# Pool rows of the quiet batches: gathered into spare buffers and added by GpSimd, in place of an accumulating gather

## The chip, the cores and the metric

One core of one Trainium2 chip. The metric is the device time of one execution, in microseconds (us), of the whole program: one launch, all inputs in the chip's memory, the result written back to it.

## What is computed

The input `x` is 64 batches of 512 tokens of 512 numbers. Two residual blocks follow one another:

```python
x = x + tanh(g_xattn) * xattn(layernorm(x), ctx, ...)
x = x + tanh(g_ffn) * ffn(layernorm(x), ...)
```

The first block takes the normalised tokens through a 512x512 matrix and adds one row of a pooled context to each token. The context of a batch has 77 patches of 1024 numbers; its rows are normalised, the first 512 columns are scanned over the patches with a fixed decay (a recurrence, here a product with a 77x77 matrix), and token `s` gets the pooled row `plug[s]`, an index that follows from the patch lengths:

```python
h = rmsnorm(embeds, g_res) @ W_in + b_in
_, s = associative_scan(comb, (a_b, u), axis=1)
plug = clip(cumsum(boundary_mask, axis=1) - 1, 0, plen - 1)
return s[arange(bsz)[:, None], plug] + h
```

The second block is a mixture of 8 experts. Each token chooses two by its router's logits, and each expert takes at most 1024 tokens, in the order in which they come, so that the later tokens of a full expert are left as they are:

```python
tok, slot = nonzero(top_ids == e, size=CAPACITY, fill_value=(N, 0))
y = (xin @ W[e]) * silu(xin @ V[e]) @ W_out[e]
out = out.at[tok].add(y * w)
```

## The kernel before, in words

The program has two blocks one after the other: `mix` (the first residual block and the routing) and `experts`. All engines meet between them. In `mix` a batch of 512 tokens is four tiles of 128 tokens (`TPB = 4`); buffers with four copies (`GROUP = 4`) hold batch `b` in copy `k = b % 4`: the input `x_in`, the context `c_in`, the result `x1`, and `rows`, which holds normalised tokens for the experts' lists.

The first 16 batches are routed: beside the first residual block, their tokens are normalised a second time into `rows`, scored, and written into the experts' lists. By then every expert is full, and a flag says so. The remaining 48 batches (16 to 63) are *quiet*: only the first block is computed. This document is about them. All engines follow orders written out by hand, and semaphores join them.

One quiet batch, by engine and line of the kernel before:

- SyncE loads `x_in` (1 MB, line 367) and `c_in` (308 KB, line 368) four batches ahead, once `x1` of batch `b` is computed and its copy of `x_in` is free.
- VectorE takes the statistics of batch b+2 (line 837) and from them `spread`; GpSimd makes `scale` of it (`root`, a power, line 456); VectorE makes `shift` of that at the start of the next batch (line 853), and after it the normalised context `patch` (line 858). ScalarE makes `patch_hi` (line 705), GpSimd `patch_lo`, the rest (`lo_patch`, line 460).
- ScalarE normalises a tile into `xn` (line 711); TensorE turns it (line 553); ScalarE and VectorE split it into `xt_hi` and `xt_lo` (lines 717, 873); TensorE multiplies in three passes (lines 579 to 581); VectorE adds `x_in` and writes `x1` (line 880), which raises `x1_ready`.
- Before the last tile of batch `b` TensorE computes the pooled context of batch b+1 (`depool`, lines 565 to 567), which waits for `patch_lo` (b+1). ScalarE scales it by the gate into `gated_pool` (line 790, shown as `early` in the rows, whose memory it uses). SyncE stores that to `pool_dram` (line 414).
- From batch 17 on (`FIRST_GATHERED`) GpSimd then adds the pooled rows: for each tile an indirect DMA reads 128 rows of `pool_dram` by the indices `plug_rows` and adds them to the tile of `x1` in SBUF (line 513, shown as `x<-pool_dram`). Batch 16 and those before it use a product with a one-hot matrix instead.
- SyncE waits until all four have landed (`added`) and stores `x1` (line 427).

The order of SyncE in a batch is: pool store of b+1, wait for `x1_ready`, load of b+4, wait for the gathers of `b`, store of `x1` of `b`. The order of GpSimd is: `patch_lo` (b+1), `scale` (b+2), the four gathers of `b`, each after its tile's `x1_ready`.

`experts` gathers each expert's rows of `x1` by plain indirect DMAs (line 1235, tile `acc`), which in this document serve for comparison.

Of the kernel before, what the change touches and what calls it, by code (L numbers as in the profile page):

```python
# [22 lines left out]
ALU = mybir.AluOpType  # L23
# [3 lines left out]
P = 128  # L27
BATCH, SEQ, D = 64, 512, 512
TOKENS = BATCH * SEQ
PATCHES, D_CTX = 77, 1024  # L30
# [4 lines left out]
TPB = SEQ // P  # L35
# [3 lines left out]
GROUP = 4  # L39
# [5 lines left out]
DMA = 16  # L45
# [11 lines left out]
def hold(eng, sem, count, passed):  # L57

    eng.wait_ge(sem, count)
    eng.sem_inc(passed)  # L60
# [48 lines left out]
def mix(nc, io, x1_dram, tokens_dram, shared):  # L109

    MARKS = 13
    with ExitStack() as ctx:
        def sb(name, shape, dt=F32):
            return ctx.enter_context(nc.sbuf_tensor(name, shape, dt))
# [4 lines left out]
        def sem(name):  # L119
            return ctx.enter_context(nc.semaphore(name))  # L120
# [34 lines left out]
        x1 = [sb(f"x1_{i}", [P, TPB, D]) for i in range(GROUP)]  # L155
# [14 lines left out]
        plug_rows = sb("plug_rows", [P, 2, 2 * BATCH], I32)  # L170
# [14 lines left out]
        rows = [sb(f"rows{i}", [P, TPB, ROW]) for i in range(GROUP)]  # L185
# [44 lines left out]
        x1_stored = shared.x1_stored  # L230
# [23 lines left out]
        x1_ready = sem("x1_ready")  # L254
# [10 lines left out]
        plug_rows_ready = sem("plug_rows_ready")  # L265
        gated_ready = sem("gated_ready")
        gated_stored = [sem(f"gated_stored{i}") for i in range(2)]
        added = [sem(f"added{i}") for i in range(GROUP)]
        passed = sem("passed_mix")

        r_stats_done = sem("r_stats_done")
# [16 lines left out]
        entered = [sem(f"entered{i}") for i in range(GROUP)]  # L288
# [6 lines left out]
        pool_dram = [nc.dram_tensor(f"pool_dram{i}", [PATCHES, D], F32, kind="Internal").ap() for i in range(GROUP)]  # L295
# [12 lines left out]
        ROUTED = 4  # L308
        FIRST_GATHERED = GROUP * ROUTED + 1
        FLAGS = 1  # L310
        ENTRIES = TOP_K * TPB * DMA
# [6 lines left out]
        def stored_of(b):  # L318

            return DMA * ((b - FIRST_GATHERED) // 2 + 1)  # L320

        def added_of(b):

            return TPB * DMA * ((b - FIRST_GATHERED) // GROUP + 1)

# [36 lines left out]
        with nc.Block() as block:  # L362

            @block.sync
            def _(eng):
                def load(b, k):
                    eng.dma_start(x_in[k][:], io["x"][b].rearrange("(t p) d -> p t d", p=P)).then_inc(batch_loaded[k], DMA)
                    eng.dma_start(c_in[k][:], io["ctx"][b]).then_inc(batch_loaded[k], DMA)
# [42 lines left out]
                def store_gated(b):  # L411

                    eng.wait_ge(gated_ready, b - FIRST_GATHERED + 1)
                    eng.dma_start(pool_dram[b % GROUP], gated_pool[b % 2]).then_inc(gated_stored[b % 2], DMA)

                def gathered_batch(b, k):
                    row_tiles = x1_dram[b].rearrange("(t p) d -> p t d", p=P)
                    if b + 1 < BATCH:
                        store_gated(b + 1)
                    eng.wait_ge(x1_ready, TPB * (b + 1))  # L420
                    if b + GROUP < BATCH:
                        load(b + GROUP, k)
                    if b >= FIRST_GATHERED:
                        eng.wait_ge(added[k], added_of(b))
                    halves_of_last = (slice(0, TPB - 1), slice(TPB - 1, TPB)) if b == BATCH - 1 else (slice(0, TPB),)
                    for own in halves_of_last:
                        eng.dma_start(row_tiles[:, own], x1[k][:, own]).then_inc(x1_stored[k], DMA)

                def load_first_quarter():
                    eng.wait_ge(w_lo_ready, KC)  # L430
# [20 lines left out]
            def _(eng):  # L451
# [6 lines left out]
                def lo_patch(row, k):  # L458
                    eng.wait_ge(patch_hi_ready, row + 1)
                    eng.tensor_tensor(patch_lo[k % 2][:], patch[k % 2][:], patch_hi[k % 2][:].bitcast(F32), ALU.subtract).then_inc(patch_lo_ready, 1)  # L460
# [30 lines left out]
                def turn(g, routing, last):  # L491
# [12 lines left out]
                    if routing and judged(g):  # L504
                        hold(eng, flag_ready, g - ROUTED + 2, passed)

                def add_gathered(b, k):

                    hold(eng, gated_stored[b % 2], stored_of(b), passed)
                    for t in range(TPB):  # L510
                        hold(eng, x1_ready, TPB * b + t + 1, passed)
                        column = t // 2 * BATCH + b
                        eng.indirect_dma_start(  # L513
                            x1[k][:, t, :], None, pool_dram[k], bass.IndirectOffsetOnAxis(plug_rows[:, t % 2, column:column + 1], 0),
                            bounds_check=PATCHES - 1, oob_is_err=True, compute_op=ALU.add).then_inc(added[k], DMA)

                def quiet_batch(b, k):
                    if b == FIRST_GATHERED:
                        hold(eng, plug_rows_ready, 1, passed)
                    if b + 1 < BATCH:  # L520
                        lo_patch(b + 1, (k + 1) % GROUP)
                    if b + 2 < BATCH:
                        root(b + 2, (k + 2) % GROUP)
                    if b >= FIRST_GATHERED:
                        add_gathered(b, k)

                def after(b, k):
# [3 lines left out]
                def fill_lists():  # L531
# [8 lines left out]
                    eng.wait_ge(blanked, DMA * EXPERTS * ET)  # L540

                turns(eng, turn, quiet_batch, after, fill_lists)
                eng.drain()

# [943 lines left out]
```

## Time and profile before

| | |
|---|---|
| median of 3 runs | 2189.18 us (2182.61 to 2192.19) |
| the profiled execution | 2189.74 us |
| its span, first to last instruction | 2187.9 us |
| TensorE busy | 2089.7 us, 96% of the span |
| VectorE / ScalarE / GpSimd busy | 1125.6 / 837.0 / 726.3 us |
| mean granted TensorE clock | 0.98 of full speed |
| moved by the DMA queues | 334.14 MB |

Times in rows are microseconds from the span's start, unless marked ns. PE is TensorE, DVE VectorE, ACT ScalarE, POOL GpSimd, SP SyncE. A row of the timeline gives an instruction's start, its duration, engine, line, what it writes and reads, and in brackets how long the engine had been idle and what ended that. An engine's idle time costs nothing unless another waits for it. A DMA's time to landing runs from the start of its issue to the semaphore's last count.

### The profile page before, as it was taken

The page shows a single profiled execution, that of the slowest core. Times are in us where ns is not written, and L with a number is a line of the kernel's source. Part 1 is how long each engine was busy: PE and PEld are TensorE (multiplying, and loading weights), DVE is VectorE, ACT ScalarE, POOL GpSimd, SP SyncE. Part 2 cuts the span into 40 slices and gives each one's busy share as a digit, 9 for nine tenths or more (in the row PEclk, how much of TensorE's full clock was granted, in tenths as well). Part 3 has the DMA queues.
Part 4 walks back from the last instruction along what each step waited for, and adds up shares of the span by engine and source line. Part 5 has one row for each costly group of instructions (what it writes and reads, how often), then busy time and mean ns, then how long its engine had stood idle before and what let it go on. Part 6 is the DMA issues. An engine that isn't in the chain of part 4 may idle for free. (4 is left out here: it accounts for less than half of the span.)

```text
span 2187.9 us, 29704 instructions
## 1 busy us (share of the span) xinstructions
PE 2089.7 (96%) x10087; PEld 1720.8 (79%) x10087; DVE 1125.6 (51%) x2497; ACT 837.0 (38%) x1353; POOL 726.3 (33%) x579
## 2 busy tenths in 40 slices
PE   5999999999999999898889999999999999999998
PEld 4888888877777777777668888888888888888887
DVE  7888787666666666666443243333424334243331
ACT  3556565544444444444333131231313223132230
POOL 2155555655565556656500301102011020210202
PEclk8999999999999999999989999999999999999999
DMA  4466643899999989999851422224222232332301
GB/s 141 138 217 212 235 142 115 221 241 238 247 236 234 246 224 251 238 233 243 214 168 56 136 90 92 91 64 138 77 96 86 77 125 77 101 105 63 122 22 58
DMA packets 189228, 334.14 MB, mean 153 GB/s; under 512 B 26480, under 2 KB 61300, under 8 KB 189111
## 3 DMA queue, kind: packets, MB, share of 16 engines
q1 hardware_dynamic: 140428, 231.03, 33.6%
q0 software_dynamic: 45632, 99.92, 19.7%
q10 hardware_dynamic: 3051, 1.73, 0.3%
q8 instruction: 61, 1.00, 0.2%
q14 instruction: 56, 0.46, 0.1%
HBM read 224.20 MB, written 119.05 MB: 157 GB/s over the span
## 5 line engine op out<-in xcount | busy, mean ns | idle before, releaser
L579 PE MATMUL ps_o<-w_hi,xt_hi 128*128 128x512 f32 x1024 | 430.4, 420 | 0.0
L581 PE MATMUL ps_o<-w_hi,xt_lo 128*128 128x512 f32 x1024 | 409.3, 400 | 0.0
L580 PE MATMUL ps_o<-w_lo,xt_hi 128*128 128x512 f32 x1024 | 407.4, 398 | 0.0
L1240 POOL DMA_INDIRECT out_x<-new,this_ids x64 | 68.4, 1069 | 873.1 <-DVE new L1443 873.1
L513 POOL DMA_INDIRECT x<-pool_dram,plug_rows x188 | 304.3, 1619 | 58.2 <-issue 50.1
L717 ACT ACTIVATE xt_hi<-ps_t 128x512 fp32r<-128x512 f32 x256 | 151.9, 593 | 353.2 <-PE ps_t L553 353.2
L880 DVE SCALAR_TENSOR_TENSOR x<-ps_o,gate,x_in 128x512 f32<-128x512 f32 x256 | 191.1, 747 | 145.0 <-PE ps_o L581 116.5
L1432 DVE TENSOR_TENSOR prod<-ps_a,silu 128x512 f32<-128x512 f32 x128 | 88.5, 692 | 301.8 <-PE ps_a L1283 280.0
L581 PEld LDWEIGHTS ps_o<-w_hi,xt_lo 128*128 128x128 f32 x1024 | 196.6, 192 | 45.0
L579 PEld LDWEIGHTS ps_o<-w_hi,xt_hi 128*128 128x128 f32 x1024 | 197.4, 193 | 36.5
L580 PEld LDWEIGHTS ps_o<-w_lo,xt_hi 128*128 128x128 f32 x1024 | 198.0, 193 | 35.2
L1374 ACT ACTIVATE h_hi<-prod 128x512 fp32r<-128x512 f32 x128 | 80.9, 632 | 370.2 <-DVE prod L1432 370.2
L873 DVE TENSOR_TENSOR xt_lo<-ps_t,xt_hi 128x512 fp32r<-128x512 f32 x256 | 176.8, 691 | 80.5 <-ACT xt_hi L717 74.9
L837 DVE BATCH_NORM_STATS2 tile_stats<-x_in 128x6 f32<-128x512 f32 x256 | 174.7, 685 | 82.4 <-DMA c_in<-in_ctx 82.4
L456 POOL TENSOR_TENSOR scale<-spread,half 128x5 f32<-128x5 f32 x64 | 77.8, 1216 | 389.8 <-DVE spread L848 389.8
L711 ACT ACTIVATE xn<-x_in,shift,scale 128x512 f32<-128x512 f32 x256 | 206.1, 806 | 1.8 <-DVE shift L853 1.8
L553 PE MATMUL ps_t<-eye,xn 128*128 128x128 f32 x1024 | 158.2, 278 | 49.9 <-ACT xn L711 48.1
L1281 PE MATMUL ps_y<-o_hi,h_hi 128*128 128x512 f32 x512 | 205.0, 400 | 0.0
L1281 PE MATMUL ps_g<-t_hi,wv_hi 128*128 128x512 f32 x512 | 200.0, 391 | 1.5 <-DVE t_lo L1394 1.5
L1283 PE MATMUL ps_y<-o_hi,h_lo 128*128 128x512 f32 x512 | 200.1, 391 | 0.0
L553 PEld LDWEIGHTS ps_t<-eye,xn 128*128 128x128 f32 x1024 | 127.5, 143 | 92.2 <-ACT xn L711 60.1
L1282 PE MATMUL ps_g<-t_lo,wv_hi 128*128 128x512 f32 x512 | 199.8, 390 | 0.0
(136 smaller groups left out, 3667.4 us busy)
## 6 DMA issues: line engine op xcount, KB each, us to landing
x_in<-in_x SPq DMA_DIRECT2D x64, 1024.0 KB
out_x<-x SPq DMA_DIRECT2D x63, 1024.0 KB, 6.6
c_in<-in_ctx SPq DMA_DIRECT2D x64, 308.0 KB
tok<-tokens_dram SPq DMA_DIRECT2D x64, 256.0 KB, 2.8
o_raw<-in_W_out SPq DMA_DIRECT2D x64, 256.0 KB, 4.4
weights<-in_W SPq DMA_DIRECT2D x16, 512.0 KB, 3.8
weights<-in_V SPq DMA_DIRECT2D x16, 512.0 KB, 5.5
wv_raw<-in_W SPq DMA_DIRECT2D x16, 512.0 KB, 4.0
```

The source lines that it names most:

```text
L513: eng.indirect_dma_start(x1[k][:, t, :], None, pool_dram[k], bass.IndirectOffsetOnAxis(plug_rows[:, t % 2, column:column + 1], 0), bounds_ ...
L553: mm = eng.transpose(ps_t[j][:, c * P:(c + 1) * P], xn[j][:, c * P:(c + 1) * P], eye[:])
L579: eng.matmul(ps_o[j][:], xt_hi[j][:, own], w_hi[:, c, :], start=c == 0, stop=False)
L580: eng.matmul(ps_o[j][:], xt_hi[j][:, own], w_lo[:, c, :], start=False, stop=False)
L581: mm = eng.matmul(ps_o[j][:], xt_lo[j][:, own], w_hi[:, c, :], start=False, stop=last and c == KC - 1)
L711: eng.activation(xn[t % 2][:], x_in[k][:, t, :], ACT.Identity, bias=shift[k % 2][:, t:t + 1], scale=scale[k % 2][:, t:t + 1]).then_inc(nor ...
L837: eng.bn_stats(tile_stats[k % 2][:, t, :], x_in[k][:, t, :]).then_inc(stats_done, 1)
L873: eng.tensor_tensor(xt_lo[j][:], ps_t[j][:], xt_hi[j][:].bitcast(F32), ALU.subtract).then_inc(lo_ready, 1)
L880: eng.scalar_tensor_tensor(x1[k][:, t, :], ps_o[t % 2][:], gate[:], x_in[k][:, t, :], ALU.mult, ALU.add).then_inc(x1_ready, 1)
L1281: eng.matmul(out, s_hi, m_hi, start=first, stop=False)
L1282: eng.matmul(out, s_hi, m_lo, start=False, stop=False)
L1283: return eng.matmul(out, s_lo, m_hi, start=False, stop=last)
```

## The change

In the quiet batches from 17 on, the indirect DMAs no longer add: they copy the pooled rows into `rows[k]`, whose normalised tokens no longer matter once routing has ended (GpSimd first waits until the last list entries were sent from it). GpSimd adds `rows[k]` to `x1[k]` with four `tensor_tensor` instructions one batch later. SyncE stores batch b-1's `x1` after those adds (`summed`), between the pool store of b+1 and the wait for `x1_ready` of `b`. The bounds check of the gathers now drops an index out of range where it raised an error before; none is. Only the last batch is gathered and added in its own turn.

```diff
-        added = [sem(f"added{i}") for i in range(GROUP)]
+        gathered = [sem(f"gathered{i}") for i in range(GROUP)]
+        summed = sem("summed")
...
+                def store_summed(b, k):
+
+                    row_tiles = x1_dram[b].rearrange("(t p) d -> p t d", p=P)
+                    if b == BATCH - 1:
+                        eng.wait_ge(summed, TPB * (b - FIRST_GATHERED + 1) - 1)
+                        eng.dma_start(row_tiles[:, 0:TPB - 1], x1[k][:, 0:TPB - 1]).then_inc(x1_stored[k], DMA)
+                        eng.wait_ge(summed, TPB * (b - FIRST_GATHERED + 1))
+                        eng.dma_start(row_tiles[:, TPB - 1:], x1[k][:, TPB - 1:]).then_inc(x1_stored[k], DMA)
+                    else:
+                        if b >= FIRST_GATHERED:
+                            eng.wait_ge(summed, TPB * (b - FIRST_GATHERED + 1))
+                        eng.dma_start(row_tiles, x1[k][:]).then_inc(x1_stored[k], DMA)
+
                 def gathered_batch(b, k):
-                    row_tiles = x1_dram[b].rearrange("(t p) d -> p t d", p=P)
                     if b + 1 < BATCH:
                         store_gated(b + 1)
+                    if b >= FIRST_GATHERED:
+                        store_summed(b - 1, (k - 1) % GROUP)
                     eng.wait_ge(x1_ready, TPB * (b + 1))
                     if b + GROUP < BATCH:
                         load(b + GROUP, k)
-                    if b >= FIRST_GATHERED:
-                        eng.wait_ge(added[k], added_of(b))
-                    halves_of_last = (slice(0, TPB - 1), slice(TPB - 1, TPB)) if b == BATCH - 1 else (slice(0, TPB),)
-                    for own in halves_of_last:
-                        eng.dma_start(row_tiles[:, own], x1[k][:, own]).then_inc(x1_stored[k], DMA)
+                    if b == BATCH - 1:
+                        store_summed(b, k)
...
-                def add_gathered(b, k):
+                def gather_pool(b, k):
 
                     hold(eng, gated_stored[b % 2], stored_of(b), passed)
+                    if b >= FIRST_GATHERED + GROUP:
+                        hold(eng, summed, TPB * (b - GROUP - FIRST_GATHERED + 1), passed)
                     for t in range(TPB):
-                        hold(eng, x1_ready, TPB * b + t + 1, passed)
                         column = t // 2 * BATCH + b
                         eng.indirect_dma_start(
-                            x1[k][:, t, :], None, pool_dram[k], bass.IndirectOffsetOnAxis(plug_rows[:, t % 2, column:column + 1], 0),
-                            bounds_check=PATCHES - 1, oob_is_err=True, compute_op=ALU.add).then_inc(added[k], DMA)
+                            rows[k][:, t, 0:D], None, pool_dram[k], bass.IndirectOffsetOnAxis(plug_rows[:, t % 2, column:column + 1], 0),
+                            bounds_check=PATCHES - 1, oob_is_err=False).then_inc(gathered[k], DMA)
+
+                def add_gathered(b, k):
+
+                    eng.wait_ge(gathered[k], gathered_of(b))
+                    for t in range(TPB):
+                        eng.wait_ge(x1_ready, TPB * b + t + 1)
+                        eng.tensor_tensor(x1[k][:, t, :], x1[k][:, t, :], rows[k][:, t, 0:D], ALU.add).then_inc(summed, 1)
 
                 def quiet_batch(b, k):
                     if b == FIRST_GATHERED:
                         hold(eng, plug_rows_ready, 1, passed)
+                        for i in range(GROUP):
+                            hold(eng, entered[i], ENTRIES * (ROUTED - (i > 0)), passed)
+                    if b > FIRST_GATHERED:
+                        add_gathered(b - 1, (k - 1) % GROUP)
                     if b + 1 < BATCH:
                         lo_patch(b + 1, (k + 1) % GROUP)
+                    if b >= FIRST_GATHERED:
+                        gather_pool(b, k)
                     if b + 2 < BATCH:
                         root(b + 2, (k + 2) % GROUP)
-                    if b >= FIRST_GATHERED:
+                    if b == BATCH - 1:
                         add_gathered(b, k)
```

GpSimd's order in the kernel before, from `patch_lo` of batch 21 on (L460 is `lo_patch`, L456 `root`, L513 the accumulating gather; in brackets the semaphores waited for, `x3` three alike):

```order
L460 TENSOR_TENSOR patch_lo1<-patch1,patch_hi1 78x512 [waits patch_hi_ready]
L456 TENSOR_TENSOR scale0<-spread0,half 128x5 [waits normed,spread_ready]
L513 DMA x1_0<-pool_dram0,plug_rows 128x512 [waits gated_stored0,x1_ready]
L513 DMA x1_0<-pool_dram0,plug_rows 128x512 [waits x1_ready] x3
L460 TENSOR_TENSOR patch_lo0<-patch0,patch_hi0 78x512 [waits patch_hi_ready]
```

The gathers of batch 20 are the last of the batch's instructions, and nothing on GpSimd waits for their landing.

The same engine in the changed kernel, from the adds of batch 20 on (L535 is the add, L472 `lo_patch`, L526 the plain gather, L468 `root`):

```order
L535 TENSOR_TENSOR x1_0<-x1_0,rows0 128x512 [waits x1_ready,gathered0]
L535 TENSOR_TENSOR x1_0<-x1_0,rows0 128x512 [waits x1_ready] x3
L472 TENSOR_TENSOR patch_lo0<-patch0,patch_hi0 78x512 [waits patch_hi_ready]
L526 DMA rows1<-pool_dram1,plug_rows 128x512 [waits gated_stored1,summed]
L526 DMA rows1<-pool_dram1,plug_rows 128x512 x3
L468 TENSOR_TENSOR scale1<-spread1,half 128x5 [waits normed,spread_ready]
L535 TENSOR_TENSOR x1_1<-x1_1,rows1 128x512 [waits x1_ready,gathered1]
```

The gathers moved ahead of `scale`, and the add of what they bring stands right behind it, with a wait for `gathered1`.

SyncE's order in the changed kernel (L415 is the pool store, L428 the store of `x1`, L368 and L369 the loads):

```order
L415 DMA pool_dram3<-early 77x512 [waits gated_ready]
L428 DMA out_x<-x1_1 128x4x512 [waits summed]
L368 DMA x_in2<-in_x 128x4x512 [waits x1_ready]
L369 DMA c_in2<-in_ctx 77x1024
L415 DMA pool_dram0<-early 77x512 [waits gated_ready]
```

The store of `x1` moved ahead of the load, and it is that of the batch before.

## Rows read from the trace of the kernel before

**Rows 1.** The windows view: us, busy by engine, TensorE's granted clock, DMA share, GB/s.

```profile
200.00:300.00 100.00, 100.00 (x620) 86.36 (x618) 80.34 (x308) 59.89 (x102) 53.44 (x53) 1.00 0.58 197
392.00:1057.00 665.00, 617.64 (x2950) 498.71 (x2949) 415.52 (x880) 325.62 (x528) 396.28 (x265) 0.97 0.93 238
```

**Rows 2.** The waits view, 350 to 1110 us: us in total, times, longest.

```profile
PE ps_t L553 <- ACT xn L711: 47.1, 25, 4.0
...
DVE tile_stats L837 <- DMA c_in<-in_ctx: 82.4, 28, 5.3
...
SPq L427 <- DMA x<-pool_dram,plug_rows: 502.0, 43, 14.3
```

**Rows 3.** The timeline of GpSimd, `scale` in four batches.

```profile
392.01 1.17 POOL L456 TENSOR_TENSOR scale<-spread,half 128x5 f32<-128x5 f32 x1 [7.70 <-DVE spread L848]
...
405.49 1.20 POOL L456 TENSOR_TENSOR scale<-spread,half 128x5 f32<-128x5 f32 x1 [3.26 <-DVE spread L848]
...
432.47 1.20 POOL L456 TENSOR_TENSOR scale<-spread,half 128x5 f32<-128x5 f32 x1 [3.22 <-DVE spread L848]
...
1056.91 1.20 POOL L456 TENSOR_TENSOR scale<-spread,half 128x5 f32<-128x5 f32 x1 [3.51 <-DVE spread L848]
```

**Rows 4.** The DMA view, 500 to 900 us: q1 is SP's, q0 GpSimd's.

```profile
q1 hardware_dynamic: 32723, 68.21, 54.0%
q0 software_dynamic: 15091, 27.47, 39.5%
```

**Rows 5.** The DMA view, 1110 to 2187 us, the expert stage.

```profile
q0 software_dynamic: 10240, 33.56, 9.4%
```

**Rows 6.** The timeline of GpSimd: what it does plainly, elsewhere.

```profile
26.85 1.33 POOL L487 TENSOR_TENSOR w_lo<-weights,w_hi 128x512 fp32r<-128x512 f32 x1
...
371.38 0.97 POOL L471 DMA_INDIRECT tokens_dram<-rows,slot  x1 [0.30 <-issue]
372.65 0.97 POOL L471 DMA_INDIRECT tokens_dram<-rows,slot  x1 [0.30 <-issue]
373.64 1.30 POOL L460 TENSOR_TENSOR patch_lo<-patch,patch_hi 78x512 fp32r<-78x512 f32 x1
...
1067.00 1.57 POOL L513 DMA_INDIRECT x<-pool_dram,plug_rows  x1 [0.16 <-issue]
```

**Rows 7.** The tile `acc`: its four gathers issued at 1253.0 to 1257.0.

```profile
DMA to landing us min/median/max: 3.5/3.7/3.9
```

**Rows 8.** The tile `acc`: its four gathers issued at 1117.3 to 1122.1.

```profile
DMA to landing us min/median/max: 5.3/6.0/6.4
```

**Rows 9.** The timeline of SyncE, a burst of loads ahead of one gather.

```profile
1217.07 0.92 SPq L1209 DMA_DIRECT2D o_raw<-in_W_out  x2
```

**Rows 10.** The tile `acc`: its one gather issued at 1217.7.

```profile
DMA to landing us min/median/max: 6.8/6.8/6.8
```

**Rows 11.** The tile `pool_dram`: the 188 accumulating gathers.

```profile
DMA to landing us min/median/max: 4.5/9.2/13.5
```

**Rows 12.** The timeline of one gathered batch, 703 to 708 us.

```profile
703.38 0.47 PE L565 MATMUL ps_d<-patch_hi,decay_hi 78*77 78x512 f32 x1
...
704.86 0.67 ACT L790 ACTIVATE early<-ps_d,gate 77x512 f32<-77x512 f32 x1
...
706.44 1.20 POOL L456 TENSOR_TENSOR scale<-spread,half 128x5 f32<-128x5 f32 x1 [3.23 <-DVE spread L848]
...
707.10 0.75 DVE L880 SCALAR_TENSOR_TENSOR x<-ps_o,gate,x_in 128x512 f32<-128x512 f32 x1 [0.73 <-PE ps_o L581]
```

**Rows 13.** The timeline of SyncE: one batch's issues, and the stage's last store.

```profile
709.09 0.41 SPq L427 DMA_DIRECT2D out_x<-x  x1
...
710.04 0.41 SPq L367 DMA_DIRECT2D x_in<-in_x  x1
...
1092.24 0.48 SPq L427 DMA_DIRECT2D out_x<-x  x1
```

**Rows 14.** The tile `c_in`, 350 to 1110 us: durations in ns, min/median/max.

```profile
L858 DVE SCALAR_TENSOR_TENSOR patch<-c_in,scale,gain_ctx x47: 739/742/796, 366.7 to 1059.3; 77x512 f32<-77x512 f32 x47
```

More of the change, by code:

```diff
@@ L320, in stored_of, with gathered_of @@
             return DMA * ((b - FIRST_GATHERED) // 2 + 1)
-        def added_of(b):
+        def gathered_of(b):
             return TPB * DMA * ((b - FIRST_GATHERED) // GROUP + 1)
```

## The prediction

> **What bounds the kernel now.** I read the busy time by stretches first. In the routed batches TensorE is busy for all of 100 us; in the stretch from 392 to 1057 us, 44 of the 47 gathered batches, it is busy for 617.6 of 665 us while the DMA engines are busy for 0.93 of the time, against 0.58 before [rows 1]. So in this stage TensorE starves, and only there is anything to win. The list of waits says on what: TensorE waits 47.1 us for the normalised tiles (ScalarE's `xn`), VectorE 82.4 us for loads, and SyncE stands 502 us, 43 times, at the store of `x1` until the accumulating gather has landed [rows 2]. The pace is read from GpSimd's `scale` (one per batch): 392.01 to 405.49, and on average the same to 432.47, is 13.49 us a batch while the prefetched batches last; from 392.01 to 1056.91 there are 44 batches in 664.9 us, 15.11 us each [rows 3]. So 13.49 is what TensorE needs, and 1.6 us a batch is lost to late loads.
>
> **Why they are late.** In the stretch 500 to 900 us the SP queue takes 54.0% of the engines' time and the GpSimd queue 39.5% [rows 4]: of 15.11 us that is 8.2 and 6.0 us a batch, together more than TensorE's 13.49. The 6.0 us are four accumulating gathers of 256 KB. In the expert stage the same queue moves 128 tiles of that size, without adding, in 9.4% of 1077 us [rows 5]: 0.79 us each, 3.2 us for four. The change makes the gathers plain, so the DMA work falls to 8.2 + 3.2 = 11.4 us a batch, below 13.49. The old limit goes. SyncE's 502 us go too: it now stores batch b-1, whose sums are old. Both are true gains and cost nothing elsewhere.
>
> **What the change puts in their place: a loop on GpSimd.** In program order GpSimd now does, per batch: four adds (b-1), `patch_lo` (b+1), four gathers (b), `scale` (b+2), and then the next four adds, which wait until all four gathers (b) have landed. Only `scale` stands between the last gather and that wait. So one turn of the loop cannot be shorter than T = S + L, where L is the time from the issue of a batch's last gather to its landing, and S is the rest, by rows:
> - four adds of 128x512: the trace has the subtraction of that shape at 1.33 us and the 78x512 one at 1.30 [rows 6]; I take 1.30, so 5.20;
> - `patch_lo`, 1.30; the idle time from it to the first gather, 0.16 [rows 6];
> - three steps from gather to gather: plain indirect DMAs start 1.27 us apart (371.38, 372.65) [rows 6], so 3.81.
> S = 10.47 us. `scale` (1.20 us) and the last gather's own 0.99 us (372.65 to 373.64) lie inside L, and so are free. The accumulating issues had no adds behind them; what the gathers save in issue time, the adds use up.
>
> **L.** Four gathers in a row beside little traffic landed 3.5 to 3.9 us after their issue [rows 7]. Four issued while weight loads run took 5.3 to 6.4 [rows 8], and one issued just after a burst of loads (the last of it issued at 1217.07 [rows 9]) took 6.8 [rows 10]. The accumulating ones took 9.2 in the median [rows 11], which bounds it from above. So T is at least 10.47 + 3.5 = 14.0, already over 13.49: **GpSimd, not TensorE, sets the pace**, even in the best case; at 4.64 the loop equals the old 15.11.
>
> Which L applies follows from where the loop locks. The wait that ends last is then TensorE's for `patch_lo` (b+1), just before its pooling product. In the trace that product starts at 703.38, the gated pool is ready at 704.86 + 0.67 (2.15 us later), and the last `x1` tile of the batch at 707.10 + 0.75 (4.47 us later) [rows 12]. With the product released by `patch_lo`, the last gather is issued 0.16 + 3.81 = 3.97 us after it. SyncE issues the pool store at 2.2 us, the 1 MB store of `x1` at about 2.7, and the 1.3 MB load at 4.5 (a store, the pool store and the load took 0.95 us from first to last issue in the old order, 709.09 to 710.04 [rows 13]). So the last two gathers always come into the middle of a 2.5 MB burst, 1.3 us after its large store and 0.5 us before its load. The nearest rows are those of gathers in a burst [rows 8, 10], not the quiet ones [rows 7]: the mean of 5.3, 6.0, 6.4 and 6.8 is 6.1. I take L = 6.1, T = 16.6.
>
> **The sum.** The loop starts with slack: the first adds (batch 17) start when `scale` ends, at 393.2 [rows 3], so the next `patch_lo` ends at 393.2 + 5.2 + 1.3 = 399.7. TensorE needs it 3.06 us before the next `scale` (703.38 to 706.44 [rows 12]), at 402.4, and 13.49 us later each time: 415.9, 429.4, 442.9; with L growing from 3.5 to 4.5 it falls behind at the last of these, for batch 22. From there 41 turns lead to batch 63's. Then come the gathers and adds of 62 and 63, with no loads beside them: 2 x (3.97 + 5.20) + 2 x 4.5 = 27.3 us, and 0.5 for the last store's issue. SyncE thus issues its last store at 442.9 + 41 T + 27.8 = 470.7 + 41 T. Before, that was 1092.24 + 0.48 [rows 13]. After it the experts' stage follows as before, so the change in time is 41 T - 622.0, or 41 L - 192.7. With L = 6.1 it is +57 us. The profiled execution took 2189.74 us, 0.6 above the median of the runs, so **2247 us** for it and 2246 for the median.
>
> The end of the stage is thus no gain: the last accumulate's flight goes, but two rounds of gather and add take its place. The hold on `entered` waits for entries long landed; the other new waits (`summed` ahead of the gathers, four batches old) are met. Both cost their issue, under 0.2 us. VectorE, ScalarE and TensorE get the same instructions as before.
>
> A rule on the adds speaks against the change. The trace shows VectorE's two-input `patch` at 742 ns, 796 at the most [rows 14], and GpSimd's subtraction at 1.30. The Trainium skill (SBUF — State Buffer, "SBUF: two separate sides") says that such a VectorE instruction and a GpSimd one exclude each other on a shared port. No run here shows four adds a batch beside it; at worst it would add an estimated 0.74 us a turn, 30 us.
>
> **The rivals.**
> 1. *The queues share the engines fairly* (faster). If a gather is served in turn with the burst instead of behind it, three overlapping tiles of 0.79 us take twice as long: the last lands 3.5 + 0.8 = 4.3 us after issue, T = 14.8, 2173 us; with no collision at all (L = 3.5) 2140. For it: the gathers beside little traffic landed in 3.5 to 3.9 [rows 7]. Against it: all five rows in a burst, 5.3 to 6.8. The Trainium skill (DMA: Bandwidth & Descriptors, "Queues, rings and completion order") states this rule: each engine goes round its queues, packet by packet. By the rule the rows of 6.8 and 6.4 [rows 8, 10] should not be; the trace so far leans against it. I give 0.27 to L under 4.43.
> 2. *No net change*: the last gather gets in ahead of the load, behind the store alone (L 4.43 to 4.97, 2179 to 2201). The 0.5 us between the two issues make this possible. 0.15.
> 3. *Worse than forecast*: the last gather waits for both store and load; L = 7.4 gives 2300. Or the plain gathers are as slow as the accumulating ones, the change not doing what it says: L = 9.2 gives 2374. The first is within the forecast's case; the second has 0.03 and speaks against rows 5.
> 4. *TensorE-bound at 13.49* would need L under 3.0; no row has it. Left out.
>
> **Numbers.** The forecast's case, L from 5.0 up, has 0.58 with rival 3, and its own range is 2214 (L 5.3) to 2300 (L 7.4). A measurement here can tell about 0.5%, 11 us, from no change: L from 4.43 to 4.97. So faster 0.27, same 0.15, slower 0.58. The range that should hold 8 in 10 has to reach into rival 1: from 2150 (L = 3.7) to 2300.
>
> **What would show it.** Right: SyncE's wait for the gather is gone; GpSimd has, behind each `scale`, an idle time of some 3 us that ends with a gather's landing; the median landing of the gathers is about 6; TensorE's waits name `patch_lo` (GpSimd) instead of `xn`; one turn is 16 to 17 us; DMA share near 0.7. Wrong: `scale` to `scale` under 15 us with gathers landing in 3.5 to 4.4; or adds far from 1.30; or TensorE waiting for loads still.

## The result, and the profile after

The changed kernel takes 2351.36 us in the median (2346.97 to 2354.36, six runs) against 2189.73 us of the kernel before beside it (2181.95 to 2192.19, six runs). The ratio is 1.0745 with a 95% interval of 1.0723 to 1.0768: slower by 162 us, where 57 were forecast. The sign was right, and the time lies outside the range.

The list of waits of the changed kernel, 350 to 1260 us (engine, what it was to do, what it waited for: us in total, times, longest), and below it SyncE's own, 390 to 1260 us:

```profile
POOL x L535 <- DMA rows<-pool_dram,plug_rows: 269.8, 46, 8.1
PE ps_d L591 <- issue: 125.2, 44, 6.9
...
PE ps_t L579 <- ACT xn L737: 1.2, 2, 0.8
```

```profile
SPq L415 <- ACT early L816: 567.2, 44, 16.3
SPq L368 <- DVE x L906: 154.0, 43, 4.3
```

SyncE no longer waits for a gather in any turn of the loop, and TensorE hardly ever for `xn` [rows 2]. In their place GpSimd waits 46 times for the landing of the plain gathers, 5.9 us each time, and TensorE 44 times at `ps_d`, the pooling product. The view names no releaser there ("issue"); the timeline does, because the product starts when `patch_lo` ends. One turn of GpSimd, and SyncE's issues in the same stretch (start, duration, engine, line, instruction, and in brackets the idle time before it and what ended that):

```profile
714.43 1.29 POOL L472 TENSOR_TENSOR patch_lo<-patch,patch_hi 78x512 fp32r<-78x512 f32 x1
715.86 1.08 POOL L526 DMA_INDIRECT rows<-pool_dram,plug_rows  x1
717.24 1.00 POOL L526 DMA_INDIRECT rows<-pool_dram,plug_rows  x1 [0.30 <-issue]
718.54 1.00 POOL L526 DMA_INDIRECT rows<-pool_dram,plug_rows  x1 [0.30 <-issue]
719.85 0.99 POOL L526 DMA_INDIRECT rows<-pool_dram,plug_rows  x1 [0.30 <-issue]
720.86 1.22 POOL L468 TENSOR_TENSOR scale<-spread,half 128x5 f32<-128x5 f32 x1
728.05 2.55 POOL L535 TENSOR_TENSOR x<-x,rows 128x512 f32<-128x512 f32 x2 [5.98 <-DMA rows<-pool_dram,plug_rows]
```

```profile
717.45 0.31 SPq L415 DMA_DIRECT2D pool_dram<-early  x1
717.80 0.41 SPq L428 DMA_DIRECT2D out_x<-x  x1
721.86 0.39 SPq L368 DMA_DIRECT2D x_in<-in_x  x1
722.30 0.56 SPq L369 DMA_DIRECT2D c_in<-in_ctx  x1
```

```profile
715.81 0.42 PE L591 MATMUL ps_d<-patch_hi,decay_hi 78*77 78x512 f32 x1 [1.70 <-issue]
```

The last row, TensorE's in the same stretch, starts 0.09 us after `patch_lo` ended at 715.72. From the last gather's issue (719.85) to the additions (728.05) there are 8.20 us. Plain gathers of the same size in a quiet moment took 3.5 to 3.9 [rows 7]. Around this one lie SyncE's 1 MB store, issued 2.05 us before it, and the load, 2.01 us behind it. In the other turns from batch 20 to 59 the store comes 1.4 to 2.1 us before the last gather, and the load, in all but one of them, 2.0 to 3.4 us behind it. What the DMA engines do in these stretches, by the windows view (us, busy by engine, granted clock, DMA share, GB/s), and over 800 us of the loop:

```profile
714.45:717.45 3.00, 1.64 (x7) 1.30 (x8) 1.96 (x9) 1.68 (x3) 2.55 (x4) 1.00 0.00 0
717.45:728.05 10.60, 10.60 (x47) 8.58 (x46) 5.41 (x9) 4.33 (x8) 4.00 (x4) 0.84 0.94 273
728.05:736.10 8.05, 4.73 (x21) 3.54 (x20) 4.63 (x12) 2.79 (x5) 7.58 (x7) 0.90 0.28 93
```

```profile
400.00:1200.00 800.00, 677.45 (x2906) 537.79 (x2904) 426.65 (x868) 323.29 (x523) 495.91 (x432) 0.87 0.63 196
```

A mean DMA share of 0.63 hides that all of a turn's traffic comes at once: the engines are full (0.94) from SyncE's pool store until the additions start, idle (0.00) just before that, and used for 0.28 of the time while GpSimd adds. In the kernel before the share was 0.93 over the whole stretch [rows 1]. The landing times of all 188 gathers, and the queues from 500 to 900 us (packets, MB, share of 16 engines):

```profile
DMA to landing us min/median/max: 3.1/6.1/10.3
```

```profile
q1 hardware_dynamic: 26473, 55.31, 39.5%
q0 software_dynamic: 6809, 22.28, 23.3%
```

**Where the 159 us of span went.** `scale` runs from 393.91 to 1206.00 us over 44 batches, 18.46 us each against 15.11 [rows 3]: 147.2 us in all. From there to the end of SyncE's last store of the stage are 42.0 us instead of 35.8, and from that store to the next stage's first load 6.9 instead of 3.3. The first `scale` is 1.9 us later. 147.2 + 6.2 + 3.6 + 1.9 = 158.9.

### The profile page after: what moved, and what is told of

It reads as the page before. It is cut to its first block and busy times, and to the rows that moved or that the text cites. A ratio compares the mean times of both kernels' runs of the same rounds, so it can differ in the third digit from the quotient of the medians.

```text
span 2346.9 us, 29798 instructions
## 1 busy us (share of the span) xinstructions
PE 2164.2 (92%) x10087; PEld 1770.8 (75%) x10087; DVE 1144.0 (49%) x2497; ACT 839.2 (36%) x1353; POOL 845.4 (36%) x767
## 5 line engine op out<-in xcount | busy, mean ns | idle before, releaser
L605 PE MATMUL ps_o<-w_hi,xt_hi 128*128 128x512 f32 x1024 | 454.3, 444 | 0.0
L607 PE MATMUL ps_o<-w_hi,xt_lo 128*128 128x512 f32 x1024 | 431.4, 421 | 0.0
L606 PE MATMUL ps_o<-w_lo,xt_hi 128*128 128x512 f32 x1024 | 430.5, 420 | 0.0
L535 POOL TENSOR_TENSOR x<-x,rows 128x512 f32<-128x512 f32 x188 | 236.1, 1289 | 269.8 <-DMA rows<-pool_dram,plug_rows 269.8
L605 PEld LDWEIGHTS ps_o<-w_hi,xt_hi 128*128 128x128 f32 x1024 | 213.3, 208 | 44.0 <-issue 4.3
L606 PEld LDWEIGHTS ps_o<-w_lo,xt_hi 128*128 128x128 f32 x1024 | 212.8, 208 | 41.4
L526 POOL DMA_INDIRECT rows<-pool_dram,plug_rows x188 | 191.1, 1017 | 50.6 <-issue 49.6
L1309 PE MATMUL ps_g<-t_hi,wv_lo 128*128 128x512 f32 x512 | 199.7, 390 | 0.0
L1308 PE MATMUL ps_y<-o_lo,h_hi 128*128 128x512 f32 x512 | 199.3, 389 | 0.0
L1307 PE MATMUL ps_a<-t_hi,wv_hi 128*128 128x512 f32 x512 | 199.3, 389 | 0.0
```

Source lines behind the costliest of these rows:

```text
L526: eng.indirect_dma_start(rows[k][:, t, 0:D], None, pool_dram[k], bass.IndirectOffsetOnAxis(plug_rows[:, t % 2, column:column + 1], 0), bou ...
L535: eng.tensor_tensor(x1[k][:, t, :], x1[k][:, t, :], rows[k][:, t, 0:D], ALU.add).then_inc(summed, 1)
L605: eng.matmul(ps_o[j][:], xt_hi[j][:, own], w_hi[:, c, :], start=c == 0, stop=False)
L606: eng.matmul(ps_o[j][:], xt_hi[j][:, own], w_lo[:, c, :], start=False, stop=False)
L607: mm = eng.matmul(ps_o[j][:], xt_lo[j][:, own], w_hi[:, c, :], start=False, stop=last and c == KC - 1)
L1307: eng.matmul(out, s_hi, m_hi, start=first, stop=False)
```

## The experiments

Theory A: a turn of GpSimd is its own work S plus the flight L of the batch's last gather, and L is long because of SyncE's store and load around it. Rival B: the gathers are slow by themselves; the later tiles of a batch read mostly one row of `pool_dram`, 128 times over. Rival C: GpSimd's own work is too long, whatever lands when.

### Take SyncE's transfers away from the gathers

**gathers_alone**: SyncE holds both the store and the load until the batch's gathers have landed.

```diff
                     if b >= FIRST_GATHERED:
+                        eng.wait_ge(gathered[k], gathered_of(b))
                         store_summed(b - 1, (k - 1) % GROUP)
```

> SyncE waits for the landing of batch b's gathers before it issues the store of x1 and the load, so that no burst runs beside the gathers; GpSimd's order is that of the change. Theory A with the burst as cause of the long flight: the last gather lands in about 4 us, a turn of 14.5 us, time about 2180. Rival B (the gathers are slow by themselves, as the last tile reads one row 128 times): the flight stays at 7 to 8 us, time about 2330.

2189.94 us in one run, level with the kernel before (2190.02). As a cause of the whole, rival B falls. The waits of this kernel from 350 to 1260 us, where 269.8 us stood in the changed one:

```profile
POOL x L536 <- DMA rows<-pool_dram,plug_rows: 108.4, 46, 3.9
```

Three more runs take apart what SyncE's two transfers do. **load_after_gathers** holds only the load back:

```diff
+                    if b >= FIRST_GATHERED:
+                        eng.wait_ge(gathered[k], gathered_of(b))
                     if b + GROUP < BATCH:
                         load(b + GROUP, k)
```

> The changed kernel whose SyncE waits for the gathers of batch b before the load of b+4 only; the store stays where it is, 2 us before the last gather. If the store is what holds the last gather, the landing stays at 6 to 8 us, turn 16.5 to 18.5, 2270 to 2350 us. If the load is, the landing falls to 4 to 5.5 us and the turn to 14.5 to 16, 2180 to 2240 us. The load itself then starts up to 6 us later in its batch; it is read four batches on.

**store_early** moves the store ahead of the pool store, and so ahead of the gathers:

```diff
-                    if b + 1 < BATCH:
-                        store_gated(b + 1)
                     if b >= FIRST_GATHERED:
                         store_summed(b - 1, (k - 1) % GROUP)
+                    if b + 1 < BATCH:
+                        store_gated(b + 1)
```

> The changed kernel with SyncE's store of batch b-1 ahead of the pool store of b+1 instead of behind it, so that it is issued when the additions of b-1 end, 1.4 us before the first gather, and no longer 2 us before the last. If the store among the gathers is what makes the last land late (theory A, and the state holds itself: TensorE waits for patch_lo, SyncE for TensorE's pooling product, and so the store falls among the gathers issued right behind patch_lo), the store is done by 718 in the trace's terms and the last gather lands in 4 to 6 us, turn 14.4 to 16.4, 2170 to 2260 us. If the load that comes 2 us behind the last gather is enough, the landing stays at 7 to 8 us, turn 17.5 to 18.5, 2310 to 2355 us.

**load_first** puts the load ahead of the store:

```diff
-                    if b >= FIRST_GATHERED:
-                        store_summed(b - 1, (k - 1) % GROUP)
                     eng.wait_ge(x1_ready, TPB * (b + 1))
                     if b + GROUP < BATCH:
                         load(b + GROUP, k)
+                    if b >= FIRST_GATHERED:
+                        store_summed(b - 1, (k - 1) % GROUP)
```

> The changed kernel with SyncE's load of batch b+4 issued before the store of b-1 instead of behind it; GpSimd's program is the same. Theory A (the last gathers of a batch stand behind the store that SyncE issues 2 us before them, and the load that comes as TensorE ends the batch): what they stand behind is the same 2.5 MB burst, only in another order, so the landing falls little, to 6 to 8 us, turn 16.5 to 18.5, 2260 to 2350 us. If the store alone matters, the landing falls to 4.4 to 6 and the turn to 15 to 16.5, 2190 to 2260 us. Rival C (GpSimd's own work is too long, whatever the landing): no change, 2330 to 2360 us.

**first_tile_rows** leaves SyncE alone and changes which rows are read: all four tiles use the first tile's indices.

```diff
-                        column = t // 2 * BATCH + b
+                        column = b
                         eng.indirect_dma_start(
-                            rows[k][:, t, 0:D], None, pool_dram[k], bass.IndirectOffsetOnAxis(plug_rows[:, t % 2, column:column + 1], 0),
+                            rows[k][:, t, 0:D], None, pool_dram[k], bass.IndirectOffsetOnAxis(plug_rows[:, 0, column:column + 1], 0),
```

> All four tiles of a batch gather the rows of its first tile (32 different rows, each four times), in place of their own, of which tiles 2 and 3 hold mostly one and the same row; the output's pooled rows are those of the first tile. Theory A with the burst as cause: the flight stays at 8 us, time 2340 to 2360. Rival B (many reads of one row): the flight falls by 2 us or more, time under 2270.

All five beside the changed kernel. The wait is the total of GpSimd's wait for landings divided by its 46 times; L is that plus 2.23 us (1.01 from the last gather's issue to `scale`, 1.22 for `scale`, from the rows above); the turn is the first to the last `scale` over 44 batches:

| kernel | near the last gather | wait | L | turn | turn - L | time |
|---|---|---|---|---|---|---|
| changed | store before, load behind | 5.87 | 8.10 | 18.46 | 10.36 | 2351.36 |
| first_tile_rows | the same, other rows | 5.48 | 7.71 | 18.09 | 10.38 | 2330.26 |
| load_after_gathers | store only | 4.53 | 6.76 | 17.07 | 10.31 | 2286.92 |
| store_early | load only | 4.11 | 6.34 | 16.79 | 10.45 | 2271.45 |
| load_first | load, then store | 3.95 | 6.18 | 16.58 | 10.40 | 2261.39 |
| gathers_alone | nothing | 2.36 | 4.59 | 14.95 | 10.36 | 2189.94 |

The column "turn - L" is 10.31 to 10.45 in all six: that is S. In each of them GpSimd waits for hardly anything but the landing, and the turn follows L as SyncE's transfers are moved: the loop is shown. The store alone lengthens the last flight by 2.2 us in the mean, the load alone by 1.8, both by 3.5. The changed kernel shows the load's part in itself: from the last gather's issue to the additions it takes 7.4 to 10.3 us for batches 19 to 59, and 6.6, 7.1 and 6.4 for batches 60 to 62, beside which no load is left. So there is no single culprit: load_after_gathers came out in the case "the store holds it", but store_early, which was to show the other side of that, between its two cases. For load_first I expected 2260 to 2350 us, and it gave the low end. There, as in store_early, the landing depends on how soon the load comes. GpSimd and SyncE of store_early, two turns:

```profile
705.44 1.00 POOL L526 DMA_INDIRECT rows<-pool_dram,plug_rows  x1 [0.30 <-issue]
...
712.84 4.98 POOL L535 TENSOR_TENSOR x<-x,rows 128x512 f32<-128x512 f32 x4 [5.18 <-DMA rows<-pool_dram,plug_rows]
...
723.19 0.99 POOL L526 DMA_INDIRECT rows<-pool_dram,plug_rows  x1 [0.30 <-issue]
...
728.85 5.03 POOL L535 TENSOR_TENSOR x<-x,rows 128x512 f32<-128x512 f32 x4 [3.43 <-DMA rows<-pool_dram,plug_rows]
```

```profile
705.85 0.40 SPq L368 DMA_DIRECT2D x_in<-in_x  x1
...
725.19 0.40 SPq L368 DMA_DIRECT2D x_in<-in_x  x1
```

With the load 0.41 us behind the last gather it lands after 7.40 us, with the load 2.00 us behind it after 5.66. A transfer issued after a gather still delays it, and the 1.8 us above are a mean over turns of both kinds.

first_tile_rows came out between its two cases. Beside this burst, reading one row many times does cost DMA work: from 500 to 900 us the GpSimd queue takes 18.3% for 22.71 MB in first_tile_rows, which is 0.845 us per tile of 256 KB, against 1.10 us (23.3% for 22.28 MB) in the changed kernel. Without the burst it costs little: gathers_alone reads the same rows as the changed kernel and takes 0.857 us a tile (22.7% for 27.78 MB). As far as these runs show, the repeats cost something only together with SyncE's transfers, and 21 of the 162 us hang on them: rival B holds for a small part.

### Shorten or spread GpSimd's own work

**add_8_columns** adds only 8 of 512 columns:

```diff
-                        eng.tensor_tensor(x1[k][:, t, :], x1[k][:, t, :], rows[k][:, t, 0:D], ALU.add).then_inc(summed, 1)
+                        eng.tensor_tensor(x1[k][:, t, 0:8], x1[k][:, t, 0:8], rows[k][:, t, 0:8], ALU.add).then_inc(summed, 1)
```

> The changed kernel whose GpSimd adds only the first 8 of 512 columns of each row (the other columns of the pooled rows are left out of the output), with the same waits, gathers and stores. Theory A (turn = own work + last landing): own work falls from 10.4 to about 6 us, so the turn falls from 18.5 to 14 to 15 us, where TensorE's need of 13.5 or the landing takes over, 2130 to 2200 us. Rival B (gathers and the burst alone set the pace, the additions lie beside them): 2300 us or more. If the additions slow VectorE by the shared port as well, spread is at 0.17 us again instead of 0.455.

2117.94 us in one run, below the expected range: the four additions take 0.67 us together, and the turn is 13.48, TensorE's pace [rows 3]. GpSimd now waits for ScalarE's `patch_hi` and VectorE's `spread` (115.8 and 125.0 us), for landings 11.5 us in all. So S matters as much as L, as a sum of the two must have it; rival C's "whatever lands when" had fallen with gathers_alone.

**wait_by_tile** keeps every instruction and lets each addition wait for its own tile:

```diff
-        gathered = [sem(f"gathered{i}") for i in range(GROUP)]
+        gathered = [[sem(f"gathered{i}_{t}") for t in range(TPB)] for i in range(GROUP)]
...
-                    eng.wait_ge(gathered[k], gathered_of(b))
                     for t in range(TPB):
+                        eng.wait_ge(gathered[k][t], gathered_of(b))
```

> The changed kernel with a semaphore for each of the four gathers of a batch, and each addition waiting for its own tile instead of for all four. Theory A (turn = GpSimd's own work + the wait for the last landing): in the changed kernel the four gathers of a batch landed 3.4, 6.4, 7.5 and 8.1 us after their issues, so the first at about 719.3, the second at 723.6, the third at 726.0, the fourth at 728.0; three of four additions (3.9 us) can run before the last landing, so the turn falls by 2.5 to 3.9 us to 14.7 to 16.2, 2170 to 2250 us. Rival B (the gathers share one landing rate which the additions would slow): 2300 us or more. Rival C (GpSimd's own work): no change.

2149.28 us in one run, below the expected range as well, with a turn of 14.12 us. I had reckoned with the landing times of the changed kernel, and these did not stay. The landings of the 188 gathers in wait_by_tile, and GpSimd's wait for them, 350 to 1260 us:

```profile
DMA to landing us min/median/max: 3.2/3.9/7.1
```

```profile
POOL x L535 <- DMA rows<-pool_dram,plug_rows: 0.8, 2, 0.5
```

The same transfers now land in 3.9 us in the median, because they fall elsewhere. The last gather of a batch is issued at 717.35, SyncE's pool store and store at 718.51 and 718.86: the gathers are ahead of the store. In the changed kernel the store stands ahead of the last gather, and it is held there. TensorE waits for `patch_lo`, so its pooling product starts 0.09 us behind it; SyncE's pool store, and the store behind that, wait for this product; and the gathers are issued in the 4 us right behind the same `patch_lo`. Late gathers make the additions late, those make `patch_lo` late, and the store falls among the gathers again. The changed kernel shows the entry. In the second turn of its loop the last gather, issued at 405.98, lands by 410.84 (4.9 us), with the store 1.5 us behind it. In the third the loop has slipped against TensorE: the last gather is issued at 421.73, the store 0.25 us and the load 2.24 us behind it, and it lands by 430.17 (8.4 us). Only the `patch_lo` after that is late. TensorE's product for batch 20 had started without a wait; that for batch 21 is the first to wait:

```profile
419.44 0.47 PE L591 MATMUL ps_d<-patch_hi,decay_hi 78*77 78x512 f32 x1
...
436.48 0.42 PE L591 MATMUL ps_d<-patch_hi,decay_hi 78*77 78x512 f32 x1 [3.30 <-issue]
```

As long as there are loads, no later turn is back under 7.4 us. That wait_by_tile escapes only because it starts far enough from this state, I did not test by itself. What is left there is not the landing: from 400 to 1000 us its `patch` takes 1846 ns and its `shift` 812 in the mean, much as in add_two_later below, whose turn is 14.10.

### Take the landing off the loop

**add_two_later** adds, and stores, two batches later, and the last two batches at the end; on GpSimd, and likewise for `store_summed` on SyncE:

```diff
-                    if b > FIRST_GATHERED:
-                        add_gathered(b - 1, (k - 1) % GROUP)
+                    if b > FIRST_GATHERED + 1:
+                        add_gathered(b - 2, (k - 2) % GROUP)
```

> The adds and the store of x1 come one batch later still (b-2), so nothing waits for gathers just issued; GpSimd does the same work. Theory A (the loop add-after-landing sets the pace): the turn falls from 18.5 to TensorE's 13.5 us, time 2110 to 2150. Rival C (GpSimd's work itself, adds and gathers, is too much): the turn stays above 16 us, time above 2240.

2149.89 us (2147.34 to 2150.27), ratio 0.9823 (0.9804 to 0.9842): the loop is broken, and the kernel is faster than both. But a turn takes 14.10 us, not 13.48. VectorE from 400 to 1000 us, by shape (busy, mean ns):

```profile
L886 DVE SCALAR_TENSOR_TENSOR patch<-c_in,scale,gain_ctx 77x512 f32<-77x512 f32 x42 | 78.0, 1856 | 0.0
L881 DVE SCALAR_TENSOR_TENSOR shift<-moments,scale 128x4 f32<-128x4 f32 x42 | 33.7, 801 | 0.0
```

`patch` took 744 ns before, 742 at the median [rows 14], and `shift` 148. Here both stand right behind `scale`, where GpSimd's additions stand too. **gather_behind_scale** puts the gathers behind `scale` instead:

```diff
-                    if b > FIRST_GATHERED + 1:
-                        add_gathered(b - 2, (k - 2) % GROUP)
                     if b + 1 < BATCH:
                         lo_patch(b + 1, (k + 1) % GROUP)
-                    if b >= FIRST_GATHERED:
-                        gather_pool(b, k)
+                    if b > FIRST_GATHERED + 1:
+                        add_gathered(b - 2, (k - 2) % GROUP)
                     if b + 2 < BATCH:
                         root(b + 2, (k + 2) % GROUP)
+                    if b >= FIRST_GATHERED:
+                        gather_pool(b, k)
```

> As add_two_later (additions and store two batches later), with GpSimd's turn in another order: patch_lo of b+1, the four additions of b-2, scale of b+2, the four gathers of b. In add_two_later the additions stood right behind scale, beside VectorE's shift and patch, which took 0.80 and 1.86 us there instead of 0.147 and 0.742 in accumulate_old_store; its turn was 14.1 us instead of 13.5. Theory A (the two engines shut each other out of SBUF while GpSimd adds, and that costs add_two_later its 0.6 us a turn): patch near 0.74 us again beside the gathers, turn 13.4 to 13.7 us, gathers still landing in about 4 us, 2115 to 2140 us. Rival (the additions only shut out what VectorE does elsewhere, spread and the statistics, and scale comes late instead): patch short but turn 14 us or more, 2145 to 2165 us.

**2125.09 us** (2123.84 to 2126.64), ratio **0.9708** (0.9689 to 0.9727): the fastest kernel that computes the whole result. The same two rows, and the windows view from 392 to 985 us:

```profile
L886 DVE SCALAR_TENSOR_TENSOR patch<-c_in,scale,gain_ctx 77x512 f32<-77x512 f32 x44 | 32.6, 742 | 0.0
...
L881 DVE SCALAR_TENSOR_TENSOR shift<-moments,scale 128x4 f32<-128x4 f32 x44 | 6.4, 146 | 0.0
```

```profile
392.00:985.00 593.00, 593.00 (x2948) 486.13 (x2948) 418.46 (x879) 322.92 (x528) 504.69 (x436) 1.00 0.83 267
```

TensorE is busy for all 593 us, a turn is 13.48. One forecast of mine missed: the gathers do not land in 4 us but in 7.9 in the median. Nobody waits for them: a long flight off the loop costs nothing.

### The other half of the change alone

**accumulate_old_store** is the kernel before, accumulating gathers included, with SyncE's new order only: the store of b-1 ahead of the load of b+4.

```diff
+                def store_added(b, k):
+                    row_tiles = x1_dram[b].rearrange("(t p) d -> p t d", p=P)
                     if b >= FIRST_GATHERED:
                         eng.wait_ge(added[k], added_of(b))
...
+                def gathered_batch(b, k):
+                    if b + 1 < BATCH:
+                        store_gated(b + 1)
+                    if b >= FIRST_GATHERED:
+                        store_added(b - 1, (k - 1) % GROUP)
+                    eng.wait_ge(x1_ready, TPB * (b + 1))
+                    if b + GROUP < BATCH:
+                        load(b + GROUP, k)
+                    if b == BATCH - 1:
+                        store_added(b, k)
```

> The kernel before with SyncE's new order alone: gathers accumulate as before, and SyncE stores batch b-1 ahead of the load. If the DMA engines' work bounded the kernel before (14.1 us of 15.11 a batch): a turn of 14.1 to 15.1 us, 2145 to 2189. If SyncE's wait for the gather was what made the loads late: 13.5 us, about 2120.

2154.65 us (2153.11 to 2157.01), ratio 0.9852 (0.9832 to 0.9872): 35 us gained by the order of SyncE's queue alone, with a turn of 14.26 us and the two queues at 55.2% and 43.1% of the engines' time, together still full. Of the 65 us by which gather_behind_scale beats the kernel before, the last 30 came with the plain gathers. The accumulating ones keep the engines busy for 14.0 us of a turn here (98.3% of 14.26), more than TensorE's 13.48; that this is why they stop short of it is argued, not tried.

## Why the prediction was right and wrong

- **What bounded the kernel before** (late loads; DMA engines full): held. The turn of 15.11 us fell to 14.26 with SyncE's order alone (accumulate_old_store), and to 13.48 with the plain gathers and the additions off the loop (gather_behind_scale).
- **SyncE's wait is a true gain**: held, 35 us when alone.
- **The loop T = S + L, with S = 10.47**: held. S is 10.41 us in the turn shown (18.61 from 709.44 to 728.05, less 8.20) and 10.31 to 10.45 in six kernels.
- **The lock** (TensorE's wait turns to `patch_lo`, and SyncE's store then falls 1.3 us before the last gather): held, with the store 1.4 to 2.1 us before it. In the turn shown the store came 2.08 us after `patch_lo` (2.7 forecast), the last gather 4.13 (3.97).
- **L = 6.1**: this is the step that failed. I took the mean of the rows of gathers in a burst [rows 8, 10] and set the "waits for both store and load" of rival 3, 7.4 us, at the edge of the range; it was 8.1 in the mean and 8.2 to 8.4 in the locked turns shown. The forecast sign "median landing about 6" came out true, 6.1, and says nothing: the loop waits for the last of four, and in the turn shown they land after 3.4, 6.4, 7.5 and 8.1 us. By load_after_gathers, 6.76 is what the store alone makes of it, so 6.1 was about the price for one transfer where two collide. One of those rows I also read wrongly: the row of loads is of two issues, from 1217.07 to 1217.99 [rows 9], so the gather issued at 1217.7 stood beside the last load and not behind it. I had seen the load come 0.5 us behind the last gather; it came 2.0 to 3.4 us behind and still added 1.3 us. GpSimd's idle time was 5.9 us a turn, not some 3, and the turn 18.46, not 16 to 17. From `patch_lo` of batch 22 to that of batch 63 (455.23 to 1218.30) each of the 41 turns took 18.61 us, where 10.47 + 6.1 = 16.57 were forecast: 83.7 us of the 102 by which the profiled execution (2348.71 us) missed 2247.
- **The start of the lock**: with batch 21, not 22. `patch_lo` of batch 19 ended at 401.82 (399.7 forecast), and three turns of 15.74, 18.82 and 18.85 us led to that of batch 22 at 455.23, not 442.9: 12.3 us. I let the flight grow slowly from 3.5 us to 4.5; the first ones took 4.0 and 4.8, the next 8.4. In the first two turns `patch` also met the additions, which took 5.5 us for four instead of the forecast 5.20.
- **The end**: from the last `patch_lo` (1218.30) to the end of SyncE's last store (1248.02) are 29.7 us, not 27.8, and the next stage's first load follows 3.6 us later behind that store than before; why it does was not tried. With 83.7 and 12.3 these 5.5 us are 101.5 of 102.
- **Rival 1** (a fair share for the gathers, L 4.3, 2173 us) fell as a price: the last gather took 8.1 us, and 4.59 only with both transfers away. But my picture that the gathers stand behind the burst was not right either. The two queues are served in the same stretches: from 719.85 to 722.85 us the GpSimd queue has 25.3% of the engines' time and SyncE's 74.0%; from 723.5 to 725.5 the gathers have 92.4%; from 725.5 to 728.05, beside the load, 24.1% against 65.0%. The Trainium skill (DMA: Bandwidth & Descriptors, "Queues, rings and completion order") says that each engine goes round its queues packet by packet. The trace agrees in that both queues are served at once, but it does not show the half share that I had priced. Why the gathers get a quarter, these runs do not tell.
- **DMA work 11.4 us a batch**: one gathered tile takes 1.10 us of the engines, not 0.79. Its repeated rows are not the whole reason, since the same rows take 0.857 us in gathers_alone and 0.806 in gather_behind_scale (23.7% for 30.85 MB). Over the whole turn the work does not decide: the share is 0.63.
- **The shared port**: I priced it at 0.74 us a turn at worst. In the changed kernel `patch` takes 768 ns in the mean: it met the additions in the first two turns alone (1850 and 1859 ns). `spread` takes 455 ns instead of 170; its long cases stand beside `patch_lo`, mostly, and not beside the additions (at 696.32 it takes 1140 ns beside a `patch_lo` that runs from 696.18 to 697.43); in add_8_columns it is back at 170. It cost little, as GpSimd waited for `spread` four times in all, 12.9 us. Where `shift` and `patch` meet the additions (add_two_later) they lose 1.77 us together, and the turn 0.62. The Trainium skill's exclusion of such a pair (SBUF — State Buffer, "SBUF: two separate sides") agrees in kind with these rows.
- **TensorE's clock** was no step of mine. The granted clock was 0.87 over the loop, against 1.00 in gathers_alone: the engine stands at `ps_d` for 2.8 us a turn in the mean and 6.9 at most, and in the burst's stretch, where it works without a gap, the grant was 0.84, a mix of the 2.4 and 1.2 GHz levels. That this makes TensorE's batch longer, and so moves the load behind the gathers, is argued; what it alone is worth was not tried.

## What to carry to other kernels

When a wait is taken off a transfer's queue and its consumer becomes a compute engine in a fixed order, write down that engine's turn as own work plus the flight of the last transfer, and price the flight with everything that other queues issue around it, before and behind, not by the median of the tile. If it closes a loop, give the data one more turn before it is used (two batches instead of one took 201 us off here), or let each consumer wait for its own transfer (202 us off, in one run), and look then for which engine's work the new instructions stand beside. Two halves of a change are worth measuring apart: here SyncE's order alone was worth 35 us.

## What was not expected of the hardware

- A 1.3 MB load issued 2.0 to 3.4 us after an indirect gather still lengthened its landing (6.76 without it, 8.1 with it).
- Gathers of which the later ones read mostly one row took 1.10 us of the engines per tile of 256 KB beside SyncE's store and load, against 0.845 with the first tile's rows; the same rows took 0.857 with those transfers held back.
- A VectorE instruction of 128x4 numbers (`shift`) went from 148 to 801 ns beside GpSimd's additions, more than half of one of them (1.3 us).
- The accumulating gathers land after 9.5 us in the median in accumulate_old_store, with the two queues at 98% together, and the kernel is still faster than before: it was their place in SyncE's order that cost.
